# Second layer of a four-layer kernel: projection ahead of routing, and the first three attention steps ahead of the experts

## The chip, the cores and the metric

One core of one Trainium2 chip runs the whole program. The metric is device microseconds of one execution; the number compared is the median of several runs of the same kernel. A profile comes from one further execution, recorded by the hardware profiler.

## The reference

2048 tokens (4 batches of 512) of width 128 go through four layers. Each layer normalises x, computes a mixing branch s and a feed-forward branch g from the same normalised xn, and adds their product:

```
xn = layernorm(x)
s  = attention_like(xn)          # layer 0 retention, 1 and 3 causal attention, 2 a gated scan
g  = silu(experts(xn))           # each token goes to its best one or two experts
x  = x + s * g
```

The layer that matters here is the second (index 1):

```
q, k, v = split(xn @ in_proj.T)                        # 16 heads of 8
s = softmax(q k^T / sqrt(8) + causal mask) v @ out_proj.T
gates = softmax(xn @ gate_w + gate_b); top two of 8, renormalised
g = silu(sum over the two: gate * (relu(xn @ W1[e] + b1[e]) @ W2[e] + b2[e]))
```

Attention and experts of a layer both need only xn; they meet in `s * g`.

## The kernel before

The program is written by hand, one instruction list per engine, with semaphores between them; each engine works through its own list in order. So what sets the order of the work is the order of the calls in the five lists at the end of `build` (`@block.sync`, `gpsimd`, `scalar`, `vector`, `tensor`), and a wait holds up all that follows in the same list. Matmul results stand in eight banks (`banks[:, 0..7]`).

For the second layer the calls before the change are, in this order:

- **norm, then routing.** `norm_tensor` turns xn and ends with the routers' logits (L628). `routing_vector` reads the logits (L673, the part called `read`), then picks two experts per token, and from counts per expert works out each row's place in a sorted table (`slots`, L756; the part called `rest`). `routing_tensor` and `routing_scalar` supply the counts and one exponential.
- **send_rows** (GpSimd, L803): 2 x 16 indirect transfers write each tile of 128 rows of xn to its two places in `rows_in` in HBM. The first 16 wait for `route_first`, the others for `route_slots`.
- **project** (`project_*`): per batch, TensorE computes q, k and v (L1261, L1263), VectorE adds biases and splits q and k into three bfloat16 parts each (L1448 to L1461), SyncE stores the parts to HBM (L1162), from where the stacks of the heads are loaded (L1171). TensorE may start when VectorE has raised `at_biased`, ahead of its loop (L1440). `project_gpsimd` copies the values of four head groups (`values_of`, L1206).
- **experts1**: 10 groups of 4 tiles in two passes of five (a loop). SyncE loads a group's rows (L1651), TensorE turns them (L1675), multiplies by W1 (L1684) and W2 (L1691); ScalarE copies turned rows and weights (L1743, L1748) and applies relu (L1761); VectorE adds the biases (L1725, L1719); GpSimd stores the results to `rows_out` (L1770). At the head of a pass each engine reads the experts' numbers of 20 tiles into registers (`experts_of`). SyncE's first load waits until TensorE has raised `f1_turned` by 4, which `experts1_tensor` does at its start. ScalarE and GpSimd end with a wait for all ten stores (`rows_stored[1]`, 160).
- **attend**: 16 groups of four heads, pipelined over steps t = 0 to 18. In step t, A fills scores of group t and takes their maxima (TensorE L1283 to L1291, VectorE L1475); M splits the maxima of group t-1 on GpSimd (L1234 to L1242), turns them on TensorE (L1353), copies them on ScalarE (L1551), and SyncE writes them into the stack (L1201); B computes scores of group t-2 again with the maxima taken off (L1311 to L1333), exponentials on ScalarE (L1564) and sums with the values (L1360); O turns and divides group t-3 (L1390, L1571, L1487). Steps 3 to 14 run in a loop, the others are unrolled (`all_steps`). From step 1 on GpSimd also fetches three tiles of the experts' rows per step (L813), 32 in all. In step 16 VectorE combines them (`gate_vector`).
- Between the experts and attention SyncE loads the first stacks (`first_stacks_sync`) and, when the experts' rows are stored, six weight arrays of the third layer (L2212 to L2217).

The fourth layer (run 1) uses the same `project_*` and `attend_*` functions with no rows to send.

Of the kernel before, what the change touches and what calls it, by code (L numbers as in the profile page):

```python
# [12 lines left out]
P = 128  # L13
# [21 lines left out]
LATE = 19072  # L35
# [94 lines left out]
def build(nc, a, out, scratch):  # L130
    ctx = ExitStack()
    with ctx:
# [999 lines left out]

        def all_steps(eng, run):

            for t in range(3):
                yield Step(t, None, run)
            with eng.Fori(0, 3) as i:
                for t in range(3, 7):
                    yield Step(t, i, run)
            for t in range(15, GROUPS + 3):  # L1140
                yield Step(t, None, run)

        def project_sync(sp, run):
# [40 lines left out]
        def attend_sync(sp, run, steps):  # L1184
# [4 lines left out]
            for st in steps:  # L1189
                t = st.t  # L1190
                if st.turn is not None and t + 1 >= 4:
                    batch = sp.snap(st.turn + (t + 1) // 4)
                if 4 <= t + 1 < GROUPS:

                    sp.wait_ge(at_exp, st.count(NU * (t - 2), NU))
                    load((t + 1) % 4, batch if st.turn is not None else (t + 1) // 4)
                if st.has["M"]:
                    slot = (t - 1) % 4
                    first = stack_at(slot)[1]
                    sp.wait_ge(at_max_rows, st.count(t, 1))  # L1200
                    sp.dma_start(stack_q[shift_rows(slot), first:first + 4, :].rearrange("r h s -> r (h s)"), max_rows)\  # L1201
                        .then_inc(at_max_moved, 16)

        def values_of(pool, batch, slot):
# [16 lines left out]

        def attend_gpsimd(pool, run, fetches):
            OWN = 4

            for t in range(GROUPS + 3):
                st = Step(t, None, run)
# [238 lines left out]
        def attend_vector(dve, step, run, steps):  # L1465
# [27 lines left out]

            dve.memset(banks[:, 7, :], 0.0).then_inc(at_sums_zero, 1)

            for st in steps:
                if st.has["A"]:
                    stage_a(st, range(0, 8))
# [120 lines left out]

        f1 = Region(prob_at, LATE)  # L1620
        rows4 = squares.rearrange("p (n j) d -> p n j d", n=4)
        rowsT = f1("rowsT", [P, 2, 4, P])
# [37 lines left out]
        def experts1_tensor(pe):  # L1660

            pe.wait_ge(at_biased, BATCH + 2)

# [3 lines left out]
            with pe.Fori(0, PASSES[1]) as i:  # L1667
                def turn(n):
# [5 lines left out]
                    for j in range(4):  # L1674
                        ins = pe.transpose(banks[:, (0, 7)[n % 2], j * P:(j + 1) * P], rows4[:, n % 4, j, :], C["ident"])  # L1675
                    ins.then_inc(f1_turned, 1)
# [55 lines left out]
        def experts1_scalar(act):  # L1732
# [5 lines left out]
            with act.Fori(0, PASSES[1]) as i:  # L1738
                experts = experts_of(act, 1, 4 * GROUPS1 * i, 4 * GROUPS1)

                def rows_turned(n):
                    act.wait_ge(f1_turned, GROUPS1 * i + n + 5)
                    act.activation(rowsT[:, n % 2, :, :].rearrange("p j s -> p (j s)"), banks[:, (0, 7)[n % 2], :], ACT.Copy)\  # L1743
                        .then_inc(f1_rowsT, 1)
# [433 lines left out]
        def _(sp):  # L2178
# [27 lines left out]
            sp.wait_ge(scratch_filled, SCRATCH_FILLED)  # L2206
            project_sync(sp, 0)
            experts1_sync(sp)
            first_stacks_sync(sp, 0)

            sp.wait_ge(rows_stored[1], 160)
            sp.dma_start(gru_all, a["gru"]).then_inc(f2_weights, 16)  # L2212
            sp.dma_start(wgu_all, a["L2_gu"]).then_inc(f2_weights, 16)
            for n in range(2):
                sp.dma_start(wd_all[n * 64:(n + 1) * 64], a["L2_ffn_Wd"].rearrange("e f d -> f e d")).then_inc(f2_weights, 16)
            sp.dma_start(shared_w, a["L2_shared"]).then_inc(f2_weights, 16)
            sp.dma_start(shared_d, a["L2_ffn_Sd"].rearrange("(c p) d -> p c d", p=P)).then_inc(f2_weights, 16)  # L2217
            attend_sync(sp, 0, all_steps(sp, 0))
            experts2_sync(sp)

# [13 lines left out]
        def _(pool):  # L2234
# [15 lines left out]
            send_rows(pool, 1)  # L2250
            project_gpsimd(pool, 0)
            experts1_gpsimd(pool)
            attend_gpsimd(pool, 0, fetch_rows(pool, 1, 10))
            norm_gpsimd(pool, 2)
# [6 lines left out]
            project_gpsimd(pool, 1)  # L2261
            attend_gpsimd(pool, 1, iter(()))
            experts3_gate_gpsimd(pool)

        @block.scalar
        def _(act):
# [4 lines left out]
            retention_rest_scalar(act)  # L2271
            norm_scalar(act, 1)
            routing_scalar(act, 1)
            project_scalar(act, 0)
            experts1_scalar(act)
            attend_scalar(act, 0, all_steps(act, 0))
            project_out_scalar(act, 0)
# [12 lines left out]
        def _(dve):  # L2290
# [9 lines left out]
            mix_vector(dve, step, 0, lambda b: retention_s(dve, b))  # L2300
            routing_vector(dve, step, 1)
            project_vector(dve, step, 0)
            experts1_vector(dve)
            attend_vector(dve, step, 0, all_steps(dve, 0))
            mix_vector(dve, step, 1, lambda b: attention_s(dve, 0, b))
# [12 lines left out]
        def _(pe):  # L2318
# [6 lines left out]
            retention_rest_tensor(pe)  # L2325
            norm_tensor(pe, 1)
            routing_tensor(pe, 1)
            project_tensor(pe, 0)
            experts1_tensor(pe)
            attend_tensor(pe, 0, all_steps(pe, 0))  # L2330
            project_out_tensor(pe, 0)
# [89 lines left out]
```

## Time and profile before

| what | value |
|---|---|
| median of 3 runs | 1052.77 us (1051.01 to 1054.93) |
| the profiled execution's own time | 1054.25 us |
| its span, first to last instruction | 1052.6 us |
| mean granted TensorE clock | 0.837 of full speed |
| TensorE busy | 782.4 us (74%) |
| VectorE busy | 653.0 us (62%) |
| ScalarE busy | 446.7 us (42%) |
| GpSimd busy | 310.3 us (29%) |

Busy times are sums over the whole span, in which stages with different limits follow each other. In the profile PE is TensorE's matmuls and PEld its weight loads, DVE VectorE, ACT ScalarE, POOL GpSimd, SP SyncE; a q behind a name is the engine's sequencer, SPq for instance issuing a transfer. L12 is line 12 of the kernel before. The granted clock is a share of 2.4 GHz, 0.50 is 1.2 GHz. The chain of waits is followed back from the last instruction, at each step to what released it.

### The profile page before, as it was taken

The page shows a single profiled execution, that of the slowest core. Times are in us where ns is not written, and L with a number is a line of the kernel's source. Part 1 is how long each engine was busy: PE and PEld are TensorE (multiplying, and loading weights), DVE is VectorE, ACT ScalarE, POOL GpSimd, SP SyncE. Part 2 cuts the span into 40 slices and gives each one's busy share as a digit, 9 for nine tenths or more (in the row PEclk, how much of TensorE's full clock was granted, in tenths as well). Part 3 has the DMA queues.
Part 4 walks back from the last instruction along what each step waited for, and adds up shares of the span by engine and source line. Part 5 has one row for each costly group of instructions (what it writes and reads, how often), then busy time and mean ns, then how long its engine had stood idle before and what let it go on. Part 6 is the DMA issues. An engine that isn't in the chain of part 4 may idle for free.

```text
span 1052.6 us, 19028 instructions
## 1 busy us (share of the span) xinstructions
PE 782.4 (74%) x6304; PEld 521.6 (50%) x6305; DVE 653.0 (62%) x1135; ACT 446.7 (42%) x954; POOL 310.3 (29%) x450
## 2 busy tenths in 40 slices
PE   3868877245078997999976556879744799999985
PEld 3446544242078974555545336756433565555442
DVE  3612566857324356888854642455796978888678
ACT  3212222240044634777765103342244127777753
POOL 2511544327601013543101471176511111111001
PEclk9889999658579896999985777985675959999998
DMA  9943000003613325332100014221420552222001
GB/s 335 320 134 121 18 15 11 9 16 135 204 41 98 72 80 108 81 79 67 37 1 1 28 50 140 69 61 27 123 61 15 179 133 57 54 56 52 2 1 40
DMA packets 72305, 82.42 MB, mean 78 GB/s; under 512 B 9664, under 2 KB 55872, under 8 KB 72000
## 3 DMA queue, kind: packets, MB, share of 16 engines
q1 hardware_dynamic: 64736, 64.22, 21.3%
q0 software_dynamic: 7520, 17.58, 5.7%
q8 instruction: 27, 0.44, 0.2%
q14 instruction: 22, 0.18, 0.1%
HBM read 47.30 MB, written 34.08 MB: 77 GB/s over the span
## 4 chain that ended last, share of the span: by engine, by line
PE 50%; DVE 18%; issue 10%; POOL 8%; ACT 7%; DMA 4%; SPq 2%; ACTq 1%; DVEq 0%; POOLq 0%
POOL rows_in L803 7%; PE banks L1360 7%; PE banks L1311 5%; PE banks L1684 4%; PE banks L1283 3%; PE banks L1691 3%; PE banks L628 2%; PE banks L889 2%; PE banks L2126 2%; PE banks L1390 2%; ACT arena L1564 2%; PE banks L373 2%; PE banks L1827 2%; PE banks L1820 2%; PE banks L1288 2%
## 5 line engine op out<-in xcount | busy, mean ns | idle before, releaser
L1475 DVE TENSOR_REDUCE arena<-banks 128x1 f32<-128x384 f32 (+3 forms) x352 | 207.5, 636 | 48.9 <-PE banks L1291 45.8
L1564 ACT ACTIVATE arena<-banks 128x512 f32<-128x512 f32 x320 | 178.1, 596 | 77.3 <-PE banks L1333 76.7
L1283 PE MATMUL banks<-arena 56*128 56x384 bf16 (+3 forms) x512 | 131.0, 321 | 2.9 <-DVE arena L1475 1.2
L1311 PE MATMUL banks<-arena 56*128 56x384 bf16 (+3 forms) x512 | 118.9, 304 | 13.1 <-DMA arena<-arena 6.8
L803 POOL DMA_INDIRECT rows_in<-xn,slots x80 | 83.0, 1038 | 79.1 <-DVE slots L756 39.6
L1288 PE MATMUL banks<-masks 64*128 64x128 bf16 (+2 forms) x352 | 90.4, 257 | 0.0
L813 POOL DMA_INDIRECT arena<-rows_out,slots x80 | 81.8, 1023 | 22.3 <-issue 22.0
L1360 PE MATMUL banks<-arena 128*9 128x512 f32 (+3 forms) x1024 | 86.8, 434 | 0.0
L1333 PE MATMUL banks<-masks 64*128 64x256 bf16 (+1 forms) x320 | 79.6, 249 | 0.0
L1311 PEld LDWEIGHTS banks<-arena 56*128 56x128 bf16 x512 | 38.8, 94 | 77.5 <-ACT arena L1564 54.1
L1291 PE MATMUL banks<-masks 64*128 64x64 bf16 (+2 forms) x352 | 73.9, 210 | 0.0
L1725 DVE TENSOR_TENSOR arena<-banks,arena 128x512 f32<-128x512 f32 x40 | 27.7, 693 | 73.0 <-PE banks L1684 73.0
L1330 PE MATMUL banks<-masks 64*128 64x128 bf16 (+1 forms) x320 | 67.0, 209 | 0.0
L1234 POOL CAST arena<-arena 128x16 bf16<-128x16 f32 x32 | 6.3, 198 | 189.6 <-DVE arena L1475 189.6
L1684 PE MATMUL banks<-arena 128*128 128x128 f32 x320 | 46.7, 295 | 13.3 <-ACT arena L1748 6.8
L1684 PEld LDWEIGHTS banks<-arena 128*128 128x128 f32 x320 | 43.3, 211 | 14.0 <-ACT arena L1748 7.0
L1283 PEld LDWEIGHTS banks<-arena 56*128 56x128 bf16 x512 | 41.7, 99 | 14.2 <-DVE arena L1475 8.1
L245 POOL TENSOR_TENSOR rstd<-var,minus_half 128x4 f32<-128x4 f32 x16 | 18.0, 1127 | 102.0 <-DVE var L180 102.0
L253 PE MATMUL banks<-const,xn 128*128 128x128 f32 x64 | 17.6, 433 | 39.2 <-ACT xn L218 24.9
L1691 PE MATMUL banks<-arena 128*128 x320 | 41.9, 276 | 0.0
L1291 PEld LDWEIGHTS banks<-masks 64*128 64x128 bf16 x352 | 35.9, 102 | 11.3 <-issue 6.1
L1748 ACT ACTIVATE arena<-arena 128x512 f32 x40 | 24.3, 618 | 39.4 <-issue 39.4
(291 smaller groups left out, 1757.3 us busy)
## 6 DMA issues: line engine op xcount, KB each, us to landing
arena<-q_rows SPq DMA_DIRECT2D x32, 224.0 KB
arena<-k_rows SPq DMA_DIRECT2D x32, 224.0 KB
rows_out<-arena POOLq DMA_DIRECT2D x22, 256.0 KB, 3.1
arena<-in_L_ffn_W SPq DMA_DIRECT2D x16, 256.0 KB, 3.3
rows_in<-zeros SPq DMA_DIRECT2D x1, 3072.0 KB, 18.3
q_rows<-arena SPq DMA_DIRECT2D x8, 384.0 KB, 2.4
k_rows<-arena SPq DMA_DIRECT2D x8, 384.0 KB, 3.6
arena<-rows_in SPq DMA_DIRECT2D x12, 256.0 KB, 3.1
```

Source lines behind the costliest of these rows:

```text
L803: pool.indirect_dma_start(out=rows_in[layer], out_offset=bass.IndirectOffsetOnAxis(ap=slots[:, k, t:t + 1].bitcast(U32), axis=0), in_=xn[: ...
L813: pool.indirect_dma_start(out=fetched[layer][:, k, t, :], out_offset=None, in_=rows_out[layer], in_offset=bass.IndirectOffsetOnAxis(ap=slo ...
L1283: pe.matmul(banks[:, bank, g * length:(g + 1) * length], stack_q[rows_at, h, qt * P:(qt + 1) * P], stack_k[rows_at, h, 0:length], start=(g ...
L1288: pe.matmul(blocks[:, :, length - P:length], ident_half[half, 0, :], later_half[half, 0, 0:heads, :], start=False, stop=False)
L1291: pe.matmul(blocks[:, :, length - P // 2:length], ident_half[half, 1, :], later_half[half, 1, 0:heads, P // 2:P], start=False, stop=True). ...
L1311: pe.matmul(banks[:, bank, col:col + SEQ - kt * P], stack_k[rows_at, h, kt * P:(kt + 1) * P], stack_q[rows_at, h, kt * P:SEQ], start=start ...
L1333: pe.matmul(blocks, ident_half[half, 1, :], earlier_half[half, 1, 0:count, :], start=False, stop=True)\
L1360: ins = pe.matmul(banks[32 * e:32 * e + D1 + 1, 7, kt * P:SEQ], v_now[:, slot, kt, e, :], prob[:, e, col:col + SEQ - kt * P], start=(kt == ...
L1475: dve.tensor_reduce(neg_max[:, st.t % 2, qt, first:first + heads], banks[:, bank, 0:heads * length].rearrange("p (g l) -> p g l", g=heads) ...
L1564: act.activation(to, scores, ACT.Exp).then_inc(at_exp, 1)
L1684: ins = pe.matmul(banks[:, 1 + k % 4, c * P:(c + 1) * P], w1_now[:, k % 4, c * P:(c + 1) * P], rowsT[:, k // 4 % 2, k % 4, :], start=True, ...
L1691: ins = pe.matmul(banks[:, 5 + k // 4 % 2, (k % 4) * D:(k % 4 + 1) * D], hidT[:, k % 4, c * P:(c + 1) * P], w2_all[:, bass.ds(experts[k], ...
```

## The change

In the second layer, the lists of all engines are put in the order: norm and reading of the logits, projection, rest of routing, sends, attention's steps 0 to 2, experts, attention's steps 3 to 18. For this the steps are cut in two generators, `experts1_tensor` waits for what steps 0 to 2 leave (maxima, exponentials, the row copy), the experts' turned rows use bank 0 alone (bank 7 now holds sums across the experts), their rows go into `xn` instead of `squares`, and their buffers lie behind `prob`. The six weight loads of the third layer move from ahead of attention to SyncE's step 15, and the rows fetched back start with step 3. VectorE's clearing of bank 7 goes from the head of attention into step 0. ScalarE's list changes as TensorE's does. The diff, cut to its core:

```diff
@@ steps
-        def all_steps(eng, run):
-            for t in range(3):
-                yield Step(t, None, run)
+        FIRST_STEPS = 3
+        def first_steps(run):
+            for t in range(FIRST_STEPS):
+                yield Step(t, None, run)
+        def later_steps(eng, run):
             with eng.Fori(0, 3) as i:
...
+        def all_steps(eng, run):
+            yield from first_steps(run)
+            yield from later_steps(eng, run)
@@ attend_sync
+                if run == 0 and t == GROUPS - 1:
+                    layer2_weights_sync(sp)
+        def layer2_weights_sync(sp):
+            sp.wait_ge(rows_stored[1], 160)
+            sp.dma_start(gru_all, a["gru"]).then_inc(f2_weights, 16)
+            sp.dma_start(wgu_all, a["L2_gu"]).then_inc(f2_weights, 16)
...
@@ experts1
-        f1 = Region(prob_at, LATE)
-        rows4 = squares.rearrange("p (n j) d -> p n j d", n=4)
+        f1 = Region(prob_at + 4 * 1280, LATE)
+        rows4 = xn.rearrange("p (n j) d -> p n j d", n=4)
@@ experts1_tensor
-            pe.wait_ge(at_biased, BATCH + 2)
+            pe.wait_ge(at_max, NF * FIRST_STEPS)
+            pe.wait_ge(at_exp, NU * (FIRST_STEPS - 2))
+            pe.wait_ge(at_max_rows, FIRST_STEPS - 1)
             pe.sem_inc(f1_turned, 4)
...
-                        ins = pe.transpose(banks[:, (0, 7)[n % 2], j * P:(j + 1) * P], rows4[:, n % 4, j, :], C["ident"])
+                        ins = pe.transpose(banks[:, 0, j * P:(j + 1) * P], rows4[:, n % 4, j, :], C["ident"])
@@ sync
             project_sync(sp, 0)
+            first_stacks_sync(sp, 0)
+            attend_sync(sp, 0, first_steps(0))
             experts1_sync(sp)
-            first_stacks_sync(sp, 0)
...
-            attend_sync(sp, 0, all_steps(sp, 0))
+            attend_sync(sp, 0, later_steps(sp, 0))
@@ gpsimd
             send_rows(pool, 1)
             project_gpsimd(pool, 0)
+            attend_gpsimd(pool, 0, range(FIRST_STEPS), iter(()))
             experts1_gpsimd(pool)
-            attend_gpsimd(pool, 0, fetch_rows(pool, 1, 10))
+            attend_gpsimd(pool, 0, range(FIRST_STEPS, GROUPS + 3), fetch_rows(pool, 1, 10))
@@ vector
-            routing_vector(dve, step, 1)
+            routing_vector(dve, step, 1, rest=False)
             project_vector(dve, step, 0)
+            routing_vector(dve, step, 1, read=False)
+            attend_vector(dve, step, 0, first_steps(0))
             experts1_vector(dve)
-            attend_vector(dve, step, 0, all_steps(dve, 0))
+            attend_vector(dve, step, 0, later_steps(dve, 0))
@@ tensor
+            project_tensor(pe, 0)
             routing_tensor(pe, 1)
-            project_tensor(pe, 0)
+            attend_tensor(pe, 0, first_steps(0))
             experts1_tensor(pe)
-            attend_tensor(pe, 0, all_steps(pe, 0))
+            attend_tensor(pe, 0, later_steps(pe, 0))
```

## Rows read from the trace of the kernel before

**Rows 1.** The head of the profile's page.

```profile
span 1052.6 us, 19028 instructions
```

**Rows 2.** Chain of waits, 200 to 300 us: start us, us, what.

```profile
227.77 0.30 DVE logits L673
...
239.08 1.06 POOL rows_in L803
...
283.69 2.23 DMA rows_in<-xn,slots
...
286.26 2.87 DMA squares<-rows_in
...
289.18 1.13 PE banks L1675 x4
```

**Rows 3.** Timeline, 205 to 300 us: start us, us, engine line op tiles [idle before].

```profile
228.10 0.29 DVE L663 TENSOR_REDUCE top<-logits 128x16 f32<-128x128 f32 x1
...
240.58 3.75 PE L1261 MATMUL banks<-arena 128*128 128x512 f32 x4 [7.35 <-DVEq L1440]
...
245.34 0.75 DVE L1448 TENSOR_SCALAR arena<-banks,arena 128x512 f32<-128x512 f32 x1 [4.68 <-PE banks L1263]
...
272.44 0.69 DVE L1461 CAST arena<-arena 128x1024 bf16<-128x1024 f32 x1
```

**Rows 4.** GpSimd's 32 sends as a group (ns min/median/max, first and last start), then its timeline.

```profile
L803 POOL DMA_INDIRECT rows_in<-xn,slots x32: 956/962/1687, 239.1 to 283.7; - x32
...
283.69 0.96 POOL L803 DMA_INDIRECT rows_in<-xn,slots  x1 [0.30 <-issue]
284.64 1.00 POOL L1206 COPY arena<-arena 128x128 f32<-128x128 f32 x4
```

**Rows 5.** Chain of waits, 376 to 424 us.

```profile
386.90 2.75 DMA rows_out<-arena
389.65 0.02 issue
389.67 0.36 SPq L2212
...
399.20 7.88 DMA arena<-arena
```

**Rows 6.** Timeline, 376 to 424 us.

```profile
386.23 0.39 PE L1283 MATMUL banks<-arena 56*128 56x128 bf16 x4 [1.10 <-DVE arena L1719]
...
393.19 0.20 POOL L1234 CAST arena<-arena 128x16 bf16<-128x16 f32 x1 [5.54 <-DVE arena L1475]
...
394.30 0.20 POOL L1242 CAST arena<-arena 128x16 bf16<-128x16 f32 x1
...
396.00 1.00 POOL L813 DMA_INDIRECT arena<-rows_out,slots  x1 [0.30 <-issue]
...
416.26 0.39 PE L1311 MATMUL banks<-arena 56*128 56x512 bf16 x1
...
416.86 1.09 ACT L1564 ACTIVATE arena<-banks 128x512 f32<-128x512 f32 x2 [1.10 <-PE banks L1333]
```

**Rows 7.** VectorE grouped by line (busy us, mean ns): 245 to 274, then 815 to 844.

```profile
L1458 DVE TENSOR_TENSOR arena<-arena 128x1024 f32<-128x1024 f32 x4 | 4.9, 1228 | 0.1
...
L1458 DVE TENSOR_TENSOR arena<-arena 128x1024 f32<-128x1024 f32 x4 | 4.9, 1226 | 0.1
```

**Rows 8.** Timeline of the fourth layer's steps 1 and 2, 806 to 885 us.

```profile
857.33 0.59 PE L1353 MATMUL banks<-masks,arena 128*12 128x128 bf16 x4
...
861.15 0.61 PE L1311 MATMUL banks<-arena 56*128 56x512 bf16 x1
...
868.08 2.53 DVE L1475 TENSOR_REDUCE arena<-banks 128x1 f32<-128x512 f32 x4 [0.85 <-PE banks L1291]
```

**Rows 9.** Busy time in a stretch: PE, PEld, DVE, ACT, POOL, then clock, DMA.

```profile
860.00:862.00 2.00, 2.00 (x17) 1.05 (x15) 2.00 (x4) 0.00 (x0) 0.00 (x0) 0.50 0.02 6
```

**Rows 10.** SyncE's timeline in step 15, and the chain at step 17.

```profile
521.32 0.70 SPq L1201 DMA_DIRECT2D arena<-arena  x1
...
532.84 0.32 PE banks L1311
```

More of the change, by code:

```diff
@@ L1202, in attend_sync @@
                         .then_inc(at_max_moved, 16)
+                if run == 0 and t == GROUPS - 1:
[4 more added lines that the diff above has]
+            sp.dma_start(wgu_all, a["L2_gu"]).then_inc(f2_weights, 16)
+            for n in range(2):
+                sp.dma_start(wd_all[n * 64:(n + 1) * 64], a["L2_ffn_Wd"].rearrange("e f d -> f e d")).then_inc(f2_weights, 16)
+            sp.dma_start(shared_w, a["L2_shared"]).then_inc(f2_weights, 16)
+            sp.dma_start(shared_d, a["L2_ffn_Sd"].rearrange("(c p) d -> p c d", p=P)).then_inc(f2_weights, 16)
         def values_of(pool, batch, slot):
@@ L1220, in project_gpsimd, with attend_gpsimd @@
                 values_of(pool, 0, slot)
-        def attend_gpsimd(pool, run, fetches):
+        def attend_gpsimd(pool, run, steps, fetches):
             OWN = 4
-            for t in range(GROUPS + 3):
+            for t in steps:
                 st = Step(t, None, run)
@@ L1491, in stage_o @@
                                   o[:, :, :, 0:D1], bcast(o_rec.unsqueeze(3), (P, BT, 4, D1)), ALU.mult).then_inc(at_o_read, 1)
-            dve.memset(banks[:, 7, :], 0.0).then_inc(at_sums_zero, 1)
             for st in steps:
+                if st.t == 0:
+                    dve.memset(banks[:, 7, :], 0.0).then_inc(at_sums_zero, 1)
                 if st.has["A"]:
@@ L1742, in rows_turned @@
                     act.wait_ge(f1_turned, GROUPS1 * i + n + 5)
-                    act.activation(rowsT[:, n % 2, :, :].rearrange("p j s -> p (j s)"), banks[:, (0, 7)[n % 2], :], ACT.Copy)\
+                    act.activation(rowsT[:, n % 2, :, :].rearrange("p j s -> p (j s)"), banks[:, 0, :], ACT.Copy)\
                         .then_inc(f1_rowsT, 1)
@@ L2207, in _ @@
             project_sync(sp, 0)
+            first_stacks_sync(sp, 0)
+            attend_sync(sp, 0, first_steps(0))
             experts1_sync(sp)
-            first_stacks_sync(sp, 0)
[L2211 to L2217, printed above, removed]
-            attend_sync(sp, 0, all_steps(sp, 0))
+            attend_sync(sp, 0, later_steps(sp, 0))
             experts2_sync(sp)
@@ L2261, in _ @@
             project_gpsimd(pool, 1)
-            attend_gpsimd(pool, 1, iter(()))
+            attend_gpsimd(pool, 1, range(GROUPS + 3), iter(()))
             experts3_gate_gpsimd(pool)
@@ L2272, in _ @@
             norm_scalar(act, 1)
+            project_scalar(act, 0)
             routing_scalar(act, 1)
-            project_scalar(act, 0)
+            attend_scalar(act, 0, first_steps(0))
             experts1_scalar(act)
-            attend_scalar(act, 0, all_steps(act, 0))
+            attend_scalar(act, 0, later_steps(act, 0))
             project_out_scalar(act, 0)
```

## The prediction

> **What bounds the kernel now.** I read the page first, for the span [rows 1]; no engine is full over it, so the change has to be costed in the two stretches that it touches. The chain of waits from 226 to 300 us [rows 2] shows the first: the logits are read at 227.77, VectorE routes, GpSimd sends 32 tiles of rows from 239.08 on, the last send lands at 285.9, the first rows come back at 289.1 and TensorE turns them at 289.18. So routing and sends are the critical path, and the timeline of VectorE [rows 3] shows the projection lying **beside** the sends: it runs from 240.58 (TensorE) and 245.34 (VectorE) to 273.13, while TensorE has nothing else to do and GpSimd is sending until 284.65 [rows 4]. Today the projection is free.
>
> The second stretch lies behind the experts. The chain from 376 to 424 us [rows 5] shows SyncE issuing the next layer's weights at 389.67, and the small copy of the maxima (line 1201), issued behind them at 399.20, landing 7.88 us later; TensorE stands for it at the head of step 2. Attention's first matmul is at 386.23 and that of step 3 at 416.26 [rows 6]: 30.0 us for steps 0 to 2.
>
> **The change part by part**, on the profile's time axis.
>
> *The projection goes ahead of routing.* Only the reading of the logits stays ahead of it. VectorE works in order, so the first pick, at 228.10 now, waits for the whole projection: from TensorE's start to VectorE's first step 245.34 - 240.58 = 4.76 us, from there to the last cast's end 273.13 - 245.34 = 27.8 us [rows 3], and some 0.2 us between; together 32.7 us. Could it be shorter without the sends beside it? The other attention layer projects with no send running, and its largest steps take 1226 ns against 1228 ns here [rows 7]. So no. The first pick comes at 260.8, and the first send, 10.98 us behind it as now (239.08 - 228.10), at 271.8: **+32.7 us** for everything that waits for routed rows. What covered the projection was the sends; that cover is gone, because the sends now wait for it. What would take up to 1.5 us off is TensorE's clock in the first projection.
>
> *The sends themselves.* Start to start they take 44.6 us now; a median send of 0.962 us and its 0.30 us gap, 31 times, make 39.4 [rows 4], so some sends (up to 1.687 us) cost 5.2 us together, and they lie where VectorE projects. Beside VectorE's reductions in attention, a GpSimd row transfer takes 1.00 us [rows 6]. In the changed kernel the sends lie beside the end of routing and those reductions. I take **-5.2 us**; the bounds are -5.2 and 0. The Trainium skill, "SBUF — State Buffer" (Who interferes with whom), says that VectorE's reductions never take the port that it shares with GpSimd, and that casts can. The 1.00 us above agrees. By that rule the sends run clean, as I take it; if reductions blocked as casts do, the sum would be 5.2 us higher.
>
> *Steps 0 to 2 between the sends and the experts.* This is where the order on GpSimd counts. Its list is: 32 sends, four copies of values, then the split of step 0's maxima. TensorE can run step 0 and the first five fills of step 1 under the sends; then it needs that split (stage M), which stands behind the last send. So most of steps 1 and 2 is **not** hidden. From the end of the last send: four value copies 1.0 us [rows 4], the five-instruction split 1.3 us (393.19 to 394.50 [rows 6]) with 0.1 us between, then from stage M's matmuls to the last reduction of step 2. The nearest rows for this are those of the other attention layer, where no weight load stood in the way: 857.33 to 870.61, 13.3 us [rows 8], at a granted clock of 0.50 (1.2 GHz) at its start [rows 9], as it would be here after TensorE's long wait. The experts' first load is not hidden either: SyncE issues it when TensorE has raised f1_turned by 4, and TensorE now does this only behind its new waits on step 2. So 0.2 us for the hand-over and 3.0 us for the load (286.26 to 289.18 is 2.9 [rows 2]). Sum 1.0 + 1.4 + 13.3 + 0.2 + 3.0 = 18.9 us from last send to first turn, against 289.18 - 284.65 = 4.5 now: **+14.4 us**. With the first two terms the first turn comes 41.9 us later than now, at 331.1.
>
> *The experts.* The same instructions; turns use bank 0 alone, but each next turn already stands behind a matmul that waited for the former turn's copy, so no wait is new. ScalarE and VectorE read the experts' numbers while TensorE does the same. Nothing.
>
> *Behind the experts.* Steps 0 to 2 are gone: **-30.0 us** [rows 6], the wait of 7 us for the maxima with them. But step 3 needs ScalarE from its first unit, and ScalarE and GpSimd wait for the experts' last store, which lands at 386.90 + 2.75 = 389.65 [rows 5]. In step 3 now the first exponential starts 416.86 - 416.26 = 0.6 us behind the first matmul [rows 6]; then it would come at 389.65 - 386.23 = 3.4 us. So **+2.8 us**, bounds 0 (if later steps catch it up) and 3.4.
>
> *The weights of the third layer*, from ahead of attention to step 15. SyncE issues step 15's maxima until 522.02 [rows 10]; the six weight loads then hold it for 399.20 - 389.67 = 9.5 us [rows 5], to 531.5, and step 16's maxima are issued behind them. If these land after 7.88 us as now, it is 539.4; TensorE needs them at 532.84 [rows 10]: **+6.6 us**, on ScalarE's and TensorE's chain to the end of attention. Behind the wait on TensorE are all units of step 17, its values and the last turned sums. VectorE's gate steps run under it, but they are not late. Bounds: 4 (six row fetches shared the queues before, and don't at step 15) and 9 (TensorE restarts at 1.2 GHz after the stall). The weights are needed only behind the next routing. The rows fetched back start two steps later, at three a step: still done by step 13, used at step 16. Nothing.
>
> Sum: 32.7 - 5.2 + 14.4 - 30.0 + 2.8 + 6.6 = +21.3 us. On the profiled execution's 1054.25 us that is 1075.5; the median before, 1052.77, is 1.5 us lower. I forecast **1075 us**.
>
> **The rivals.**
> 1. *The weights hide* (1068 us). If the loads drain faster with the queues to themselves, so that the maxima of step 16 land by 532.84, the 6.6 us fall away. For it: less traffic beside them. Against: the issuing alone lasts to 531.5.
> 2. *The sends are as slow as before* (1080 us): reductions or the stack loads hold GpSimd up as the casts did.
> 3. *The other side: the sends shrink.* If the 1.27 us from send to send were not GpSimd's own work but waiting for room behind the projection's stores, 32 sends alone might run at, say, 0.5 us: 16 us instead of 45.6, so -29.6 in the place of -5.2, and 1051 us. It decides the sign at 21.3 us more, a spacing of about 0.6 us. Against it: the shortest of 32 is 956 ns, the median 962 [rows 4], whether stores ran or not.
>
> **How the numbers follow.** Chances: forecast with its bounds 0.72, rival 1 0.11, rival 2 0.12, rival 3 0.05. A measurement of this kernel tells about 0.5% (5.3 us) from no change. Slower by more than that: forecast and rivals 1 and 2, less a little for terms that I have not seen, 0.92; within it 0.05; faster 0.03. The low end takes rival 1, no late restart and the quicker clock: 1075.5 - 6.6 - 2.8 - 1.5, about 1064; the high end takes slow sends, the 9 us stall and the full 3.4: 1075.5 + 5.2 + 2.4 + 0.6, about 1084. I give 1063 to 1084.
>
> **What would show it.** First send near 272 and last near 312; TensorE idle in step 1, behind its fifth fill, until GpSimd's split behind the sends; the first turn of experts near 331; no steps 0 to 2 behind the experts, step 3 starting near 428, with a short wait for ScalarE; in step 17 a wait of TensorE for the maxima's copy. The forecast is wrong if the projection takes much less than 32 us ahead of the first pick, if the split runs ahead of the sends, or if the loss ahead of the experts is smaller than the 30 us gained behind them.

## The result, and the profile after

The changed kernel takes 1079.09 us (median of 4 runs, 1076.26 to 1080.40) against 1053.51 us of the kernel before on the same chip (4 runs, 1051.01 to 1054.93): ratio 1.0232, 95% interval 1.0204 to 1.0260. It is slower, by some 25 us; 1075 us and 1063 to 1084 were forecast. The profiled execution took 1079.04 us, against 1054.25 before. Of the kernels below, one run of old_weights_later took 1839.87 us, its other four 1046.70 to 1049.27; that run stands in the kernel's median and not in its ratio.

The head of the page of the changed kernel, to hold against [rows 1]: the same number of instructions, 24.8 us more.

```profile
span 1077.4 us, 19028 instructions
```

The chain of waits of the changed kernel, 226 to 345 us (start us, us, what), to hold against [rows 2]:

```profile
229.31 3.75 PE banks L1280 x4
...
261.84 0.70 DVE arena L1480
...
273.72 1.06 POOL rows_in L803
...
313.05 0.96 POOL rows_in L803
314.01 1.00 POOL arena L1225 x4
316.32 0.59 PE banks L1372 x4
...
328.35 1.46 ACTq L1675
...
340.41 3.78 PE banks L1705 x16
```

The projection (L1280, then VectorE to L1480) is now on the chain in front of the first send; 32 sends follow one another; only then come GpSimd's copies, and stage M (L1372), which waited for the split behind them. VectorE's timeline in the same stretch [rows 3], and TensorE's:

```profile
228.78 0.29 DVE L673 TENSOR_TENSOR logits<-banks,gate_b 128x128 f32<-128x128 f32 x1 [7.83 <-PE banks L628]
...
234.81 0.75 DVE L1467 TENSOR_SCALAR arena<-banks,arena 128x512 f32<-128x512 f32 x1 [5.73 <-PE banks L1282]
...
262.74 0.29 DVE L663 TENSOR_REDUCE top<-logits 128x16 f32<-128x128 f32 x1 [0.21 <-DVE arena L1480]
...
275.80 6.12 DVE L1494 TENSOR_REDUCE arena<-banks 128x4 f32<-128x512 f32 x11
282.73 3.12 DVE L1494 TENSOR_REDUCE arena<-banks 128x4 f32<-128x512 f32 x5 [0.81 <-PE banks L1310]
```

```profile
316.32 0.59 PE L1372 MATMUL banks<-masks,arena 128*12 128x128 bf16 x4 [31.18 <-POOL arena L1261]
...
332.49 0.66 PE L1696 MATMUL banks<-const,xn 128*128 128x128 f32 x4 [3.27 <-DMA xn<-rows_in]
...
428.92 0.38 PE L1330 MATMUL banks<-arena 56*128 56x512 bf16 x1 [1.37 <-DVE arena L1740]
```

From the end of its last small matmul (285.14) to 316.32 TensorE stands for 31.18 us, with GpSimd's L1261, the split's last step, as what ended it. The first turn of the experts is L1696, 43.3 us later than in [rows 2]; step 3 opens right behind the experts at 428.92, only 12.7 us later than in [rows 6].

The rest of attention, chain of waits 536 to 572 us, answers to [rows 10]:

```profile
545.30 6.42 DMA arena<-arena
551.77 0.39 PE banks L1330
...
563.02 1.28 ACT L980
```

I cut the whole into five stretches with marks that every kernel here has: the reading of the logits (L673), the first send (L803), the first turn of the experts, ScalarE's table load behind the last exponentials of attention (L980), and the end of the span. Before it is at 227.77, 239.08, 289.18, 540.41 and 1052.6; after at 228.78, 273.72, 332.49, 563.02 and 1077.4.

| stretch | before | after | difference | forecast |
|---|---|---|---|---|
| to the logits | 227.8 | 228.8 | +1.0 | 0 |
| logits to first send | 11.3 | 44.9 | +33.6 | +32.7 |
| first send to first turn | 50.1 | 58.8 | +8.7 | -5.2 + 14.4 = +9.2 |
| first turn to table load | 251.2 | 230.5 | -20.7 | -30.0 + 2.8 + 6.6 = -20.6 |
| table load to the end | 512.2 | 514.4 | +2.2 | 0 |

### The profile page after: what moved, and what is told of

It reads as the page before. It is cut to its first block, busy times and chain, and to the rows that moved or that the text cites. A ratio compares the mean times of both kernels' runs of the same rounds, so it can differ in the third digit from the quotient of the medians.

```text
span 1077.4 us, 19028 instructions
## 1 busy us (share of the span) xinstructions
PE 791.0 (73%) x6304; PEld 525.4 (49%) x6305; DVE 653.0 (61%) x1135; ACT 446.7 (41%) x954; POOL 305.9 (28%) x450
## 3 DMA queue, kind: packets, MB, share of 16 engines
q1 hardware_dynamic: 64736, 64.22, 20.7%
## 4 chain that ended last, share of the span: by engine, by line
PE 50%; DVE 20%; issue 10%; POOL 8%; ACT 7%; DMA 3%; ACTq 1%; SPq 0%; DVEq 0%; POOLq 0%
POOL rows_in L803 7%; PE banks L1379 7%; PE banks L1330 5%; PE banks L1705 4%; PE banks L1302 3%; PE banks L1712 3%; PE banks L628 2%; PE banks L889 2%; PE banks L1409 2%; PE banks L2147 2%; ACT arena L1583 2%; PE banks L373 2%; PE banks L1848 2%; PE banks L1307 2%; PE banks L1841 2%
## 5 line engine op out<-in xcount | busy, mean ns | idle before, releaser
L1302 PE MATMUL banks<-arena 56*128 56x384 bf16 (+3 forms) x512 | 133.4, 326 | 6.9 <-DMA arena<-k_rows 3.7
L1330 PE MATMUL banks<-arena 56*128 56x384 bf16 (+3 forms) x512 | 121.8, 310 | 11.6 <-ACT arena L1583 6.7
L803 POOL DMA_INDIRECT rows_in<-xn,slots x80 | 78.1, 976 | 112.8 <-DVE slots L756 73.2
L1379 PE MATMUL banks<-arena 128*9 128x512 f32 (+3 forms) x1024 | 89.4, 445 | 0.0
L1746 DVE TENSOR_TENSOR arena<-banks,arena 128x512 f32<-128x512 f32 x40 | 27.7, 692 | 59.3 <-PE banks L1705 59.3
L1302 PEld LDWEIGHTS banks<-arena 56*128 56x128 bf16 x512 | 42.3, 100 | 18.5 <-DVE arena L1494 8.9
L1570 ACT ACTIVATE arena<-banks 12x512 bf16<-12x512 f32 x32 | 18.3, 572 | 71.6 <-PE banks L1372 71.6
```

Source lines behind the costliest of these rows:

```text
L803: pool.indirect_dma_start(out=rows_in[layer], out_offset=bass.IndirectOffsetOnAxis(ap=slots[:, k, t:t + 1].bitcast(U32), axis=0), in_=xn[: ...
L1302: pe.matmul(banks[:, bank, g * length:(g + 1) * length], stack_q[rows_at, h, qt * P:(qt + 1) * P], stack_k[rows_at, h, 0:length], start=(g ...
L1330: pe.matmul(banks[:, bank, col:col + SEQ - kt * P], stack_k[rows_at, h, kt * P:(kt + 1) * P], stack_q[rows_at, h, kt * P:SEQ], start=start ...
L1379: ins = pe.matmul(banks[32 * e:32 * e + D1 + 1, 7, kt * P:SEQ], v_now[:, slot, kt, e, :], prob[:, e, col:col + SEQ - kt * P], start=(kt == ...
```

## The experiments

My theory: the loss is three things that can each be undone alone: the projection on the path to the sends, GpSimd's list in which the split stands behind the sends, and the weights that delay step 17; and the gain behind the experts is steps 0 to 2. The rivals are told with each run. The same marks for every kernel, from its profile (stretches in us), with its time against the kernel before on the same chip:

| kernel | logits to send | send to turn | turn to table load | table load to end | median us | ratio (95%) |
|---|---|---|---|---|---|---|
| before | 11.3 | 50.1 | 251.2 | 512.2 | 1053.5 | 1 |
| changed | 44.9 | 58.8 | 230.5 | 514.4 | 1079.1 | 1.0232 (1.0204–1.0260) |
| projection_first | 44.9 | 44.8 | 250.7 | 511.7 | 1081.7 | 1.0250 (1.0234–1.0265) |
| routing_first | 11.3 | 71.8 | 230.9 | 514.3 | 1058.6 | 1.0035 (1.0013–1.0057) |
| splits_between_sends | 45.0 | 48.3 | 231.0 | 514.3 | 1067.0 | 1.0121 (1.0096–1.0146) |
| weights_later | 44.9 | 58.9 | 223.9 | 514.1 | 1073.8 | 1.0193 (1.0170–1.0216) |
| no_scalar_wait | 44.9 | 58.8 | 228.8 | 512.5 | 1074.5 | 1.0184 (1.0170–1.0198) |
| busy_ahead_of_step17 | 44.9 | 58.8 | 228.9 | 512.5 | 1077.1 | 1.0205 (1.0189–1.0220) |
| old_weights_later | 11.3 | 50.8 | 242.4 | 511.6 | 1048.9 | 0.9950 (0.9929–0.9971) |
| combined | 11.3 | 71.8 | 222.7 | 512.4 | 1049.4 | 0.9946 (0.9930–0.9961) |

The kernel before had medians of 1053.5, 1053.9 and 1055.2 us in the three groups of runs, so kernels of different groups are compared by ratio or by stretch. Group one is the changed kernel alone; group two weights_later, routing_first, splits_between_sends and old_weights_later; group three the other four.

**One part alone: the projection ahead of routing.** Edit of the kernel before, on VectorE (TensorE and ScalarE change alike; VectorE waits once more for the routed experts):

```diff
-            routing_vector(dve, step, 1)
+            routing_vector(dve, step, 1, rest=False)
             project_vector(dve, step, 0)
+            routing_vector(dve, step, 1, read=False)
```

> The kernel before with the projection alone moved ahead of routing (only the reading of the logits stays ahead of it); the attention steps all stay behind the experts, the weights stay ahead of attention, and VectorE waits for the routed experts once more at the head of the experts. My theory: the first send comes at about 272.7 to 273.7 us (239.1 before), each of the 32 sends now takes about 0.96 us because no projection lies beside them, 40.3 us from the first to the end of the last, and from there to the first turn it is 4.5 us as before: first turn near 317.5, and +28 us at the end, about 1081 us. Rival A (the sends were slowed before by something other than the projection beside them, and are short in the changed kernel for the reductions' sake or by chance): +33, about 1086. Rival B (the sends are much quicker when nothing runs beside them, 0.5 us): 1066 or less.

Its time is 1.0250 of before, +26.4 us. From logits to first send 44.9 instead of 11.3 us, from first send to first turn 44.8 instead of 50.1, -5.3. Of the 32 sends the first takes 1.06 us and all others 0.95 to 0.97; nothing of VectorE's projection lies beside them any more. Two lines of GpSimd's timeline stand for the 32:

```profile
275.28 1.06 POOL L803 DMA_INDIRECT rows_in<-xn,slots  x1 [51.16 <-DVE slots L756]
...
314.54 0.96 POOL L803 DMA_INDIRECT rows_in<-xn,slots  x1 [0.30 <-issue]
```

So the projection alone explains the size of the loss (+33.6 - 5.3), and rivals A and B fall: the sends' 5.3 us came from the projection beside them, and a send with nothing beside it still takes 0.96 us. By this the other parts of the change about cancel, which the next runs take apart.

**The projection's part undone.** Edit of the changed kernel, on VectorE (TensorE and ScalarE alike):

```diff
-            routing_vector(dve, step, 1, rest=False)
+            routing_vector(dve, step, 1)
             project_vector(dve, step, 0)
-            routing_vector(dve, step, 1, read=False)
```

> The changed kernel with the whole of routing ahead of the projection again, as in the kernel before; the three first steps of attention still stand ahead of the experts. My theory: the first send goes back from 273.7 to about 240 us, the projection lies beside the sends again, these take 45.6 instead of 40.3 us; from the last send to the first turn it is still 18.5 us, because stage M of step 1 waits for GpSimd's split that stands behind the last send. So the first turn comes at about 304 us (289.2 before, 332.5 in the changed kernel), steps 0 to 2 give back 30.7 behind the experts, and the resume (+3.4) and the third layer's weights (+6.6) stay: 33.6 - 5.3 = 28.3 us less than the changed kernel, about 1050 us, so that the order of the attention steps alone is a gain of 3 to 5 us over the kernel before. Rival: the two moves hang together, that is the attention steps under the sends need the projection early; then the split and step 1 come later still, the first turn stays beyond 315 us, and the time is 1062 or more.

The time is 1058.6 us, some 20 us less than the changed kernel and not the 28 that I expected. The first send is back at 11.3 us behind the logits, but the first turn comes 71.8 us behind the first send. The sends end at 286.23, and from there to the turn at 312.49 are 26.3 us where the changed kernel has 18.5. TensorE's timeline of this run shows the 7.8 us:

```profile
257.90 1.05 PE L1282 MATMUL banks<-arena 128*128 128x128 f32 x8
285.09 0.61 PE L1302 MATMUL banks<-arena 56*128 56x128 bf16 x4 [26.14 <-DMA arena<-k_rows]
...
296.02 0.59 PE L1372 MATMUL banks<-masks,arena 128*12 128x128 bf16 x4
```

Step 0 (L1302) can't begin under the sends, because the projected rows go out to memory and come back as stacks (k_rows) before it: VectorE's last projection step ends at 274.75, the stack lands at 285.05. The rival that the two moves hang together was right in kind: the early projection puts step 0 ahead of the sends' end (271.60 in the changed kernel), and that is worth 7.8 us: stage M (L1372) comes 9.8 us behind the sends' end here and 2.3 us behind it in the changed kernel. My 1050 us missed it, and the rival's 1062 us were not reached either.

Where the 5.3 us of the sends come from can be seen in the same run, which has the projection beside its sends again. GpSimd's timeline and VectorE's:

```profile
250.98 0.98 POOL L803 DMA_INDIRECT rows_in<-xn,slots  x1 [0.31 <-issue]
...
254.25 0.96 POOL L803 DMA_INDIRECT rows_in<-xn,slots  x1 [0.30 <-issue]
255.51 1.29 POOL L803 DMA_INDIRECT rows_in<-xn,slots  x1 [0.31 <-issue]
257.11 1.68 POOL L803 DMA_INDIRECT rows_in<-xn,slots  x1 [0.30 <-issue]
259.10 1.69 POOL L803 DMA_INDIRECT rows_in<-xn,slots  x1 [0.30 <-issue]
```

```profile
251.14 0.69 DVE L1478 CAST arena<-arena 128x1024 bf16<-128x1024 f32 x1
...
255.99 0.69 DVE L1476 CAST arena<-arena 128x1024 bf16<-128x1024 f32 x1
...
257.98 0.69 DVE L1478 CAST arena<-arena 128x1024 bf16<-128x1024 f32 x1
...
259.97 0.69 DVE L1480 CAST arena<-arena 128x1024 bf16<-128x1024 f32 x1
```

The send at 254.25, beside which VectorE has no cast, takes 0.96 us. The other four hold a whole cast each, and each ends 0.12 to 0.13 us behind its cast's end (250.98 + 0.98 against 251.14 + 0.69, and so on): a cast that begins 0.16 us into the send costs it next to nothing, one that begins 0.48 us into it 0.33 us, one that begins 0.87 us into it 0.72 us. In these rows it is the end of a send that waits for a cast. Two sends of this run begin while a cast is still running and are delayed less: the one at 249.66, 0.19 us ahead of a cast's end, takes 1.01 us, the one at 263.62, 0.31 us ahead, 1.14 us.

**GpSimd's list.** Edit of the changed kernel:

```diff
-            send_rows(pool, 1)
-            project_gpsimd(pool, 0)
-            attend_gpsimd(pool, 0, range(FIRST_STEPS), iter(()))
+            def splits(n):
+                if n == 7:
+                    project_gpsimd(pool, 0)
+                    attend_gpsimd(pool, 0, range(2), iter(()))
+                if n == 13:
+                    attend_gpsimd(pool, 0, range(2, FIRST_STEPS), iter(()))
+            send_rows(pool, 1, splits)    # calls splits(n) behind send n
```

> The changed kernel with GpSimd's list mixed: its four copies of values and the split of step 0's maxima stand behind send 8, the split of step 1's maxima behind send 14, the other 18 sends behind them. My theory is that the 18.5 us from last send to first turn are a matter of this order alone: TensorE's idle from 285 to 316 us ends, steps 1 and 2 run under the sends, and from the last send to the first turn only the load (3.0) and the hand-over are left, as in the kernel before (4.5). GpSimd's own work (1.0 + 1.3 us) and what it waits for make the sends a little longer: about -11 us at the first turn against the changed kernel, first turn near 321 us and a time of about 1068. Rival: the steps are slow for another reason (half clock, the ScalarE row copies, GpSimd beside VectorE), so that what is gained behind the sends is lost in them: within 3 us of the changed kernel, 1076 to 1079.

1067.0 us, and 10.5 us less from first send to first turn (48.3 against 58.8), as the theory has it. TensorE's timeline:

```profile
284.94 0.59 PE L1373 MATMUL banks<-masks,arena 128*12 128x128 bf16 x4 [0.78 <-POOL arena L1262]
...
293.73 0.39 PE L1373 MATMUL banks<-masks,arena 128*12 128x128 bf16 x4 [1.07 <-POOL arena L1262]
...
320.99 0.48 PE L1697 MATMUL banks<-const,xn 128*128 128x128 f32 x1 [22.07 <-DMA xn<-rows_in]
```

Stage M waits 0.78 us for the split instead of 31.18, steps 1 and 2 are done under the sends, and TensorE then stands 22.07 us for the rows. From the end of the last send (316.30) to the first turn it is 4.7 us, as in the kernel before. That the steps were late by the place of the split in GpSimd's list is thereby shown.

**The third layer's weights, in the changed kernel.** Edit:

```diff
-                if run == 0 and t == GROUPS - 1:
+                if run == 0 and t == GROUPS:
                     layer2_weights_sync(sp)
```

> The changed kernel with the six loads of the third layer's weights moved one step further, behind SyncE's last copy of the maxima (step 16), and nothing else. In the changed kernel they are issued from 538.10 to 544.42 us, the copy for step 17 goes out at 545.30 and lands at 551.7; TensorE was due at step 17 at about 548.9, waits, and then works at a granted clock of 0.50 to the end of attention: 6.6 us more than before, by my reading 2.9 of waiting and 3.7 of half clock. My theory: both go together, -6.6 us against the changed kernel, about 1072.5 us. Rival A (only the wait comes from the loads; the clock would fall at this place anyway): -2.9, about 1076. Rival B (the loads now lie beside step 17 and the output projection's reads, so as much is lost there, or the third layer's routing waits for weights that come later): 0 or slower, 1079 and up.

1073.8 us; from the first turn to the table load 223.9 us instead of 230.5, -6.6 as by the theory. By this stretch, one profile against one, rivals A and B fall; the whole time fell by some 4 us in the ratios (1.0232 to 1.0193), whose intervals overlap, and would not by itself rule out rival A. SyncE's timeline in the changed kernel shows what is gone: six loads, issued from 538.10 to 544.42 (1.80, 3.06 and shorter ones), ahead of the copy for step 17.

```profile
537.35 0.70 SPq L1208 DMA_DIRECT2D arena<-arena  x1
538.10 0.41 SPq L1216 DMA_DIRECT2D arena<-in_gru  x1
...
540.88 3.06 SPq L1220 DMA_DIRECT2D arena<-in_L_shared  x1
543.98 0.44 SPq L1221 DMA_DIRECT2D arena<-in_L_ffn_Sd  x1
545.30 0.82 SPq L1208 DMA_DIRECT2D arena<-arena  x1
```

The loads did not hold back the issue of that copy. It goes out at 545.30, right behind ScalarE's turned maxima (L1570, which end at 545.28) and 0.88 us behind the last load; TensorE was due at step 17 at 548.88, 3.58 us later. In the kernel before the copy goes out as early, at 529.26 for a step 17 at 532.84, and here at 546.32. What is late in the changed kernel is the landing: 6.42 us, where the other two kernels have no wait and so need 3.58 at most.

**Wait or clock?** Edit of the changed kernel, on TensorE at the head of step 17:

```diff
+                if run == 0 and st.t == GROUPS + 1:
+                    pe.wait_ge(at_max, NF * GROUPS)
+                    for _ in range(12):
+                        pe.matmul(banks[:, 0, :], stack_k[0:ROWS, 0, 0:P], stack_q[0:ROWS, 0, :], start=True, stop=True)
```

> The changed kernel with twelve matmuls of 128 x 512 (bf16, 64 rows, written to a bank that nobody reads) on TensorE where it otherwise waits for the maxima at the head of step 17; the weights stay where the change puts them. My theory splits the 6.6 us at this place into a wait of 2.9 us for the maxima's copy and 3.7 us because TensorE comes out of it at a granted clock of 0.50 and stays there to the end of attention. The wait stays, and the clock does not fall: -2 to -3.7 us against the changed kernel, about 1076. Rival (all 6.6 us are the wait, and the halved clock is hidden behind other engines): no change, or up to 3 us slower where the extra matmuls run on past the copy's landing.

The busy time in stretches of the changed kernel and of this one (PE, PEld, DVE, ACT, POOL busy, then the granted clock and DMA):

```profile
548.00:552.00 4.00, 1.10 (x18) 0.34 (x11) 3.97 (x2) 0.62 (x2) 0.00 (x0) 1.00 0.69 135
552.00:556.00 4.00, 4.00 (x28) 1.99 (x27) 2.45 (x2) 2.84 (x6) 0.00 (x0) 0.56 0.00 0
556.00:560.00 4.00, 4.00 (x20) 1.28 (x19) 0.00 (x0) 1.75 (x4) 0.00 (x0) 0.50 0.01 4
```

```profile
552.00:554.00 2.00, 2.00 (x11) 0.78 (x9) 1.97 (x2) 0.00 (x0) 0.00 (x0) 1.00 0.66 145
554.00:556.00 2.00, 1.47 (x16) 0.51 (x14) 1.97 (x2) 0.71 (x2) 0.00 (x0) 1.00 0.02 7
556.00:558.00 2.00, 1.76 (x18) 0.89 (x14) 1.17 (x1) 1.83 (x4) 0.00 (x0) 1.00 0.03 8
```

The wait itself, from TensorE's timeline of the changed kernel:

```profile
551.77 0.39 PE L1330 MATMUL banks<-arena 56*128 56x512 bf16 x1 [2.90 <-DMA arena<-arena]
```

In the changed kernel TensorE is idle for 2.90 us ahead of 551.77, and the granted clock then falls to 0.50 (1.2 GHz); with the extra matmuls it stays at 1.00 (2.4 GHz). Step 17's first matmul comes later here (554.78; the maxima's copy goes out at 547.98 and lands 6.76 us later), yet the table load follows 7.64 us behind it (562.42) instead of 11.25 (551.77 to 563.02). The kernel before needs 540.41 - 532.84 = 7.57 [rows 10]. So the halved clock costs 3.6 to 3.7 us of the 6.6, and about 2.9 are the wait itself. The three other kernels with the weights at step 15 bear this out: in routing_first, splits_between_sends and no_scalar_wait TensorE waits 2.8 to 3.0 us at this place, the clock falls to 0.50, and 11.06 to 11.25 us pass to the table load. Over the stretch only -1.6 us stay, because step 17 comes later. Most of that arises at step 3, where this edit changes nothing: the granted clock is 0.50 there from 434.1 to 440.9 us, in the changed kernel from 433.0 to 436.4, and step 4's copy is 1.5 us later behind step 3's first matmul (17.86 against 16.36). The time, 1.0205 against 1.0232 of before, has an interval that overlaps the changed kernel's.

**ScalarE's wait at the resume.** Edit of the changed kernel:

```diff
-            act.wait_ge(rows_stored[1], 160)
```

> The changed kernel without ScalarE's wait for the experts' last stores at the end of the experts (in the changed kernel the buffer of the exponentials shares no memory with the experts' buffers, so nothing else is needed). In the changed kernel step 3 begins at 428.92 us, its first exponential at 432.32 behind 6.09 us of idle time that ends with that store, TensorE stands until 432.98 and then works at a granted clock of 0.50 until about 437; step 4's copy of the maxima is 3.36 us late. My theory: all of it goes, -3.4 us against the changed kernel, about 1075.7 us. Rival: GpSimd's wait for the same store, which stays (it holds step 3's split), ends as late and holds TensorE in its place: within 0.7 us of the changed kernel.

Half of it. ScalarE's first exponential of step 3, in the changed kernel and then without the wait:

```profile
432.32 1.58 ACT L1583 ACTIVATE arena<-banks 128x512 f32<-128x512 f32 x3 [6.09 <-DMA rows_out<-arena]
```

```profile
428.60 1.17 ACT L1583 ACTIVATE arena<-banks 128x512 f32<-128x512 f32 x2 [3.31 <-PE banks L1352]
```

The exponentials start at once, but the chain of waits of this run goes on through the same store, by way of GpSimd's split:

```profile
428.36 2.74 DMA rows_out<-arena
...
431.46 0.21 POOL arena L1253
...
432.82 0.39 PE banks L1372 x4
```

From first turn to table load it saves 1.8 us (230.5 to 228.8), not 3.4: the rival's wait takes the place of half. The saving holds a part of the clock too: in the changed kernel the granted clock is 0.50 from 433.0 to 436.4 us, at the resume, and without the wait it stays at 1.00. The whole run gained more (1.0184 against 1.0232): 1.9 us of that lie behind the table load, where this edit changes nothing. What the last stretch depends on I have not settled; it is 511.6 to 512.5 us in six of these kernels and 514.1 to 514.4 in four. It goes with the granted clock at its start: 3 us behind the table load that is 1.00 in the six and 0.50 in the four. That the clock is the cause is not shown.

**The weights in the kernel before.** There the loads stand ahead of attention. Edit: they go behind the last copy of the maxima, as above.

```diff
-            sp.wait_ge(rows_stored[1], 160)
-            sp.dma_start(gru_all, a["gru"]).then_inc(f2_weights, 16)
...
+                if run == 0 and t == GROUPS:
+                    sp.wait_ge(rows_stored[1], 160)
+                    sp.dma_start(gru_all, a["gru"]).then_inc(f2_weights, 16)
...
```

> The kernel before with one edit: the six loads of the third layer's weights go from ahead of attention to behind SyncE's last copy of the maxima (step 16). My theory: the wait of about 7 us at the head of step 2 (the maxima's copy issued at 399.20 behind the loads, landing 7.88 us later) goes, nothing takes its place, and the time is about 1046.5 us, -6 to -7 against the kernel before. Then most of the 30 us that the change gains behind the experts is not attention hidden under the sends, but includes 7 us that the loads had cost and that moving them alone would have given. Rival: the step waits for something else at that place too (the stacks' copies, ScalarE), or the loads cost as much at their new place: within 2 us of the kernel before.

Ratio 0.9950, 5 us faster than before (3.1 to 7.5 by the interval); from first turn to table load 242.4 instead of 251.2 us, -8.8. The 8.8 compare one profile with one, and that of this kernel is its fastest run. The stretches of the kernel before, and then of this one:

```profile
400.00:404.00 4.00, 0.28 (x3) 0.07 (x1) 1.05 (x2) 0.00 (x0) 2.15 (x7) 0.50 1.18 170
404.00:408.00 4.00, 0.88 (x9) 0.72 (x11) 0.00 (x0) 0.07 (x1) 1.78 (x2) 0.50 0.44 120
408.00:412.00 4.00, 4.00 (x44) 2.76 (x41) 3.05 (x6) 3.31 (x6) 0.00 (x0) 0.55 0.00 0
```

```profile
400.00:404.00 4.00, 4.00 (x39) 2.77 (x37) 3.08 (x6) 2.05 (x4) 2.19 (x7) 0.50 0.01 2
404.00:408.00 4.00, 3.70 (x51) 1.97 (x50) 3.15 (x7) 3.36 (x7) 1.73 (x2) 1.00 0.21 56
```

TensorE's idle around 400 to 407 us is gone, and it is back at a clock of 1.00 earlier, which can explain why the saving is larger than the wait of 7 us. Here too most of the wait was the landing: in the kernel before ScalarE's turned maxima are ready at 397.56, the copy goes out at 399.20 and lands 7.88 us later; without the loads it goes out at 397.60, and step 2 begins at 400.06, 2.46 us behind. So of the 30.0 us of steps 0 to 2, 8.8 were the weights' doing by these two profiles; the change got them back by hiding the steps, and paid 6.6 of them again at step 17.

**Together.** Routing first, weights behind step 16, no wait of ScalarE (the three edits above on the changed kernel):

> Routing first (as in the run of that name), the third layer's weights behind step 16's maxima, and no wait of ScalarE for the experts' last store: the changed kernel's idea with each loss that I could name taken out, save the 23 us from the projection's end to the first turn that the run with routing first showed. If the terms add, 1058.6 - 5.5 - 3.4 = about 1049.7 us, 4 us under the kernel before, and no better than the kernel before with its weights moved alone (1048.9). Rival: the terms are not independent (the resume is hidden as soon as step 17 is not late), then about 1053.

1049.4 us, ratio 0.9946 (0.9930 to 0.9961): faster than both kernels, and no better than the kernel before with its weights moved (0.9950). The terms add: from first turn to table load 222.7 us, and 230.9 (routing_first) - 6.6 - 1.8 is 222.5.

## Why the prediction held, and where it missed

The sum came out near the time because the large terms were right; some of their parts were not. On the steps in the prediction's order:

- *The projection on the path.* Forecast +32.7, measured +33.6. Mis-sized: TensorE's part. The distance from TensorE's start to VectorE's first step was taken from [rows 3] as 4.76 us; after, it is 234.81 - 229.31 = 5.50, the whole first batch at a granted clock of 0.50 (0.91 from 244 to 246 us before). I had looked for the clock only on the side of a gain. VectorE's part is 27.7 (234.81 to 262.54) against 27.8.
- *The sends.* -5.2 forecast; first send to end of last is 40.29 (273.72 to 314.01) against 45.57 before, -5.3. (The prediction's sum is off by 0.3: 31 times 0.962 + 0.30 is 39.1, not 39.4, and would have given -5.5; start to start is 39.33 now.) Rival 2 needed reductions that hold GpSimd up: 16 of them lie beside the sends, and the sends among them take 0.96 us. The Trainium skill, "SBUF — State Buffer" (Who interferes with whom), says that a cast can take the port that VectorE shares with GpSimd for its whole length, and that VectorE's reductions never do; both agree with the rows: sends that hold a cast end only behind it, and beside reductions they take 0.96 us. Rival 3 fell with projection_first: 0.96 us alone, too.
- *Steps 0 to 2 behind the sends.* 18.9 us from last send to first turn forecast, 18.5 measured (314.01 to 332.49), by the named mechanism: the split, L1261, ended TensorE's idle, and splits_between_sends took it away. What the prediction didn't price is the other side of the same order: that only the early projection lets step 0 run under the sends (7.8 us).
- *The experts* at nothing: the offset of the first turn is 43.3 us, that of step 3 against attention's first matmul before is 428.92 - 386.23 = 42.7. Right to within 0.6.
- *-30.0 us for steps 0 to 2* holds: 428.92 is 12.66 us behind 416.26 [rows 6], so 42.69 - 12.66 = 30.0. But 8.8 of that was a price of the weights that a smaller edit gives back.
- *The resume.* +2.8 (0 to 3.4) forecast; step 4's copy of the maxima comes 3.4 us late in the net, the bound itself. The step blamed ScalarE and GpSimd together; no_scalar_wait takes out about half, and the chain of that run goes on through GpSimd's split, whose wait no run took away.
- *The weights at step 17.* +6.6 (4 to 9) forecast and 6.6 measured, with the wrong working. The step that failed is that the copy goes out late because SyncE is still issuing the loads: they are issued in 6.3 us (538.10 to 544.42), not in 9.5, and the copy goes out on time at 545.30. Only its landing is late, 6.42 us behind (7.88 forecast), which leaves a wait of 2.9 us. The other 3.7 us are TensorE's restart at a halved clock, which the prediction had only as an addition at the high end. Two errors cancelled; rival 1 (the weights hide), at no wait, would have been nearer for the wait alone.
- *Not foreseen:* +1.0 us ahead of the logits and +2.2 behind the table load. Neither lies in a part that the change touches. The first moves between 0 and 2.6 us from profile to profile (227.8 to 230.4 us to the logits); the second is open, as said. They are most of the 4 us between the forecast and the time; that the sum came so near owes 3.7 us to the two errors that cancelled.

## What to carry to other kernels

Before a step is moved ahead, look for what it was hiding under and what will wait behind it in **every** in-order list: here a projection that was free under the sends cost 33.6 us in front of them, and a split of 1.3 us behind 32 sends in GpSimd's list left TensorE idle for 31 us and cost 10.5 us in that stretch. A wait at the head of a step has a second price, the clock of the steps behind it; take both from rows, since their errors may hide one another. And before steps are hidden elsewhere, ask which part of their time is a copy that lands late behind loads: moving six loads gave 5 us with no other reordering.

## What was not expected of the hardware

A wait of TensorE that cost 2.9 us was followed by 11.25 us of work that takes 7.57 to 7.64 at a granted clock of 1.00: the clock cost more than the wait. In all four kernels with this wait (2.8 to 3.0 us) the granted clock fell to 0.50. A small copy issued after six loads landed 6.42 to 7.88 us later though its issue was late by 0 and 1.6 us only. And the delay that a cast gives a send goes by where in the send it begins (0.02, 0.33 or 0.72 us for the same cast of 0.69 us lying inside it, as shown with the run with routing first), so that a mean over sends hides it.
